# Second encoder layer multiplied into the query, key and value weights, with the whole batch in the front of the kernel

## The chip, the cores and the metric

The kernel runs on one NeuronCore of a Trainium2 chip. The metric is the device time of one execution in microseconds (us). "Span" is the time from the first to the last instruction that the profiler recorded; the execution's own time is a little longer.

## The reference

Two encoders (one for a real, one for an imaginary part, `er` and `ei`) turn 512 samples of 256 features into 4 nodes of 512 features each; 8 complex attention heads of width 64 run over the 4 nodes of a sample; the result is projected, goes through a complex matrix per node (`int_W`), a sum over node pairs weighted with the cosine of their phase difference, a normalisation, a complex measurement, a last layer, a norm and GELU. Cut to what matters:

```python
def enc(W1, b1, g, be, W2, b2):
    h = gelu(_ln(x @ W1.T + b1, g, be))
    return (h @ W2.T + b2).reshape(B, N, D)            # N, D = 4, 512; h has 256 features
sr, si = enc(er_...), enc(ei_...)
qr, kr, vr = (heads(sr @ W.T + b) for W, b in ((Wq_r, bq_r), (Wk_r, bk_r), (Wv_r, bv_r)))
qi, ki, vi = (heads(si @ W.T + b) for W, b in ((Wq_i, bq_i), (Wk_i, bk_i), (Wv_i, bv_i)))
ar = qr·kr + qi·ki;  ai = qi·kr - qr·ki                # per sample and head, 4 x 4
w = softmax(sqrt(ar**2 + ai**2 + 1e-08) * HD ** (-0.5))
out_r, out_i = w @ vr, w @ vi
attn_r, attn_i = out_r @ Wo_r.T + bo_r, out_i @ Wo_i.T + bo_i
R = attn_r @ int_Wr[n].T - attn_i @ int_Wi[n].T;  I = attn_r @ int_Wi[n].T + attn_i @ int_Wr[n].T
sup = sum over i, j of cos(phase(i, j)) * strength[i, j] * (R, I)[j]; then norm, measurement, post layer
```

## The kernel before, in words

The batch is worked in two halves of 256 samples. `timeline()` writes out one list of steps, and TensorE, ScalarE, VectorE and GpSimd each walk it in that order with code of their own; a semaphore per kind of result joins them. Each result tile of TensorE is one of 8 PSUM banks, taken in rotation in the order of the list: `begin(key)` (on TensorE) waits until the tile that stood 8 places earlier has been read by the engine that empties it. So an engine that empties tiles in list order holds TensorE back when it has something long ahead of one.

- `enc`, `encT` (lines 520, 531): first layer, layer norm, transpose and GELU for all 512 samples; result `hT`.
- `nodes` (545, per half and part): the second layer as plain f32 products, 64 matmuls of 256 columns for each half. ScalarE (742) and VectorE (977) each pass over every result and write it as a high and a low part (S), in the format `fp32r`.
- `k`, `q` (473, in `products`): projections with the three-product scheme high x high, high x low, low x high; 48 matmuls of 512 columns for each pair of heads `c` and each of k and q, in each half; the weights are split by ScalarE (717) and GpSimd (1261). ScalarE (755 to 776) and VectorE (991, 992, 1009) empty them in pieces of 64 partitions.
- `score` (578): per pair of heads and half 64 matmuls with 128 contraction rows, 32 output columns and 64 moving columns, four column groups of the array in turn. ScalarE squares (789), GpSimd adds the two parts and masks the wanted samples (1270, 1273), VectorE reduces to `diag` (1018).
- `turn`, `softmax`, `turn_back` (589, 803, 1032 to 1051, 598, 1056, 1059): one softmax for all heads of the half, spread to block-diagonal weights PR in one product with a mask.
- `value` (473): 192 split matmuls per half; `score`, `turn` and `softmax` lie among them. `mix` (629): 64 x 128 tiles with 64 moving columns.
- `attn_out` (647): 128 f32 matmuls of 512 columns per half in pairs of 64 contraction rows; emptied by ScalarE (822) and VectorE (1080, 1081).
- `inter` (669): for each of 4 column tiles `et` two steps of 24 matmuls of 256 columns; ScalarE (835) and VectorE (1095, 1097) empty them. `cosines` (1108 to 1134) and `super` (399 to 408, 1151 to 1155) of a tile follow on VectorE, behind the emptying of the next `inter` step. Those of the last tile of half 0 come behind the emptying of `nodes` and of the first `k` of half 1.
- `meas`, `norm`, `amp`, `post`: the end; for half 0 they run among the last steps of half 1.

Weights come through `ring`, three slots of 1 MB, loaded by SyncE in the order of use (457). GpSimd adds the real and imaginary `int_W` of each `inter` step ahead of it (1247). The order around the change is only the list:

```python
        steps += [("mix", h, gp) for gp in range(G // 2)]
        steps += [("attn_out", h, 0), ("attn_out", h, 1)]
```

## Time and profile before

| | |
|---|---|
| median of 3 runs | 849.73 us (849.61 to 852.28) |
| the profiled execution: own time, span | 849.7 us, 847.9 us |
| TensorE busy, matmul instructions | 739.0 us (87%), 4536 |
| VectorE busy | 481.8 us (57%) |
| ScalarE busy | 241.8 us (29%) |
| GpSimd busy | 160.3 us (19%) |
| DMA | 53.23 MB, 63 GB/s on average |
| mean granted clock of TensorE | 0.945 |

The profile is one execution. The time lost or won has to be looked for along the chain of waits, which is followed back from the last instruction; a busy share averages over stages with different limits. TensorE's granted clock is 1.00 at 2.4 GHz and 0.50 at 1.2 GHz; a window's figure is a mean of the two. An f32 matmul of the program is two MATMUL instructions in the profile, a split (`fp32r`) one is one.

### The profile page before, as it was taken

Reading aid. Unit: us, or ns where it says so; the run is one execution under the profiler, and the core shown is the slowest. Engines: PE = TensorE matmul, PEld = TensorE weight load, DVE = VectorE, ACT = ScalarE, POOL = GpSimd, SP = SyncE. Lnnn points to the kernel's source line nnn. Section 1 sums busy time; section 2 is a strip of 40 time slices with the busy share of each in tenths; the row PEclk is TensorE's granted clock in tenths of the full one; section 3 lists DMA queues with packets and bytes.
Section 4 is the critical chain, followed back from the end, with each engine's and each line's share of the span. In section 5 each row is a group of like instructions: output and inputs, shape, how many; then the busy total and the mean of one; then the engine's idle time right before and its main releaser. Section 6 shows DMA issues by size and latency. Waiting matters only on the chain.

```text
span 847.9 us, 10681 instructions
## 1 busy us (share of the span) xinstructions
PE 739.0 (87%) x4536; PEld 575.4 (68%) x4536; DVE 481.8 (57%) x657; ACT 241.8 (29%) x389; POOL 160.3 (19%) x96
## 2 busy tenths in 40 slices
PE   4999999999998999735998999999999999772582
PEld 3878888788445888624786887886448888552451
DVE  4334343344111189999698443433221499999977
ACT  1554545404000212132517545213100211021133
POOL 0031332400002221002103335001003232105042
PEclk9999999999999999966999999999999999887787
DMA  5241111100302222211401112003003222100001
GB/s 216 86 164 49 51 51 50 51 1 2 100 1 99 100 100 100 99 49 51 148 1 50 61 41 100 1 2 100 1 5 145 99 100 100 49 1 1 12 26 49
DMA packets 8879, 53.23 MB, mean 63 GB/s; under 512 B 1152, under 2 KB 1280, under 8 KB 3328
## 3 DMA queue, kind: packets, MB, share of 16 engines
q1 hardware_dynamic: 6912, 45.99, 15.5%
q0 software_dynamic: 1200, 4.98, 1.8%
q10 hardware_dynamic: 720, 1.57, 0.5%
q8 instruction: 36, 0.59, 0.3%
q14 instruction: 11, 0.09, 0.0%
HBM read 51.49 MB, written 1.05 MB: 62 GB/s over the span
## 4 chain that ended last, share of the span: by engine, by line
PE 57%; DVE 31%; ACT 4%; issue 4%; POOL 3%; DMA 1%; POOLq 0%; DVEq 0%; ACTq 0%
PE bank L473 25%; PE bank L647 13%; PE bank L669 8%; PE bank L545 5%; PE bank L629 3%; DVE T L1122 3%; DVE T L404 2%; DVE T L399 2%; DVE T L1134 2%; DVE T L1127 2%; DVE T L1120 2%; DVE T L1133 2%; DVE T L1153 2%; DVE T L1128 1%; DVE T L406 1%
## 5 line engine op out<-in xcount | busy, mean ns | idle before, releaser
L669 PE MATMUL bank<-X,ring 128*128 128x256 f32 x512 | 113.1, 379 | 0.0
L647 PE MATMUL bank<-Y,ring 64*128 64x512 f32 x512 | 110.3, 589 | 0.0
L669 PEld LDWEIGHTS bank<-X,ring 128*128 128x128 f32 x512 | 97.3, 190 | 13.2
L647 PEld LDWEIGHTS bank<-Y,ring 64*128 64x128 f32 x512 | 49.4, 187 | 59.3 <-issue 59.3
L545 PE MATMUL bank<-hT,ring 128*128 128x256 f32 x256 | 63.1, 412 | 28.9 <-DVE T L1095 17.2
L1247 POOL TENSOR_TENSOR dw<-ring 128x1024 f32<-128x1024 f32 x18 | 47.6, 2644 | 209.2 <-DMA ring<-in_wint 191.1
L473 PE MATMUL bank<-Y_split,X_split 128*128 128x512 f32 x256 | 81.3, 396 | 3.7 <-DVE X_split L977 3.7
L545 PEld LDWEIGHTS bank<-hT,ring 128*128 128x128 f32 x256 | 52.9, 209 | 39.0 <-DVE T L1095 18.0
L473 PE MATMUL bank<-X_split 128*128 128x512 f32 x192 | 75.3, 392 | 0.0
L1009 DVE TENSOR_SCALAR T<-bank,col 64x512 f32<-64x512 f32 x64 | 48.0, 750 | 39.8 <-PE bank L473 38.1
L669 PE MATMUL bank<-X,dw 128*128 128x256 f32 x256 | 59.7, 387 | 4.9 <-issue 4.9
L1080 DVE SCALAR_TENSOR_TENSOR X<-bank,col,X 128x512 f32<-128x512 f32 x16 | 12.0, 751 | 89.5 <-ACT X L822 89.5
L473 PEld LDWEIGHTS bank<-Y_split,X_split 128*128 128x128 f32 x256 | 48.8, 190 | 14.9 <-DVE X_split L977 4.5
L669 PEld LDWEIGHTS bank<-X,dw 128*128 128x128 f32 x256 | 49.6, 194 | 13.6 <-issue 6.5
L1261 POOL TENSOR_TENSOR X_split<-ring,X_split 128x1024 fp32r<-128x1024 f32 x12 | 28.9, 2426 | 155.4 <-ACT X_split L717 155.4
L473 PE MATMUL bank<-Y_split,T_split 128*128 128x512 f32 x128 | 41.3, 399 | 3.4 <-ACT T L776 3.4
L473 PEld LDWEIGHTS bank<-X_split 128*128 128x128 f32 x192 | 36.5, 190 | 7.6
L977 DVE SCALAR_TENSOR_TENSOR X_split<-bank,col,Y_split 128x256 fp32r<-128x256 f32 x64 | 26.8, 476 | 24.8 <-ACT Y_split L742 24.8
L473 PE MATMUL bank<-Y_split,dw_split 128*128 128x512 f32 x128 | 40.3, 391 | 0.0
L473 PE MATMUL bank<-X_split,Y_split 128*128 128x512 f32 x128 | 40.1, 395 | 0.0
L822 ACT ACTIVATE X<-bank,col 128x512 f32<-128x512 f32 x16 | 11.0, 689 | 98.0 <-PE bank L647 98.0
L499 PE MATMUL bank<-Y,ring 128*128 128x256 f32 x64 | 19.8, 467 | 19.5 <-DVE X L1185 10.5
(176 smaller groups left out, 1191.9 us busy)
## 6 DMA issues: line engine op xcount, KB each, us to landing
ring<-in_wint SPq DMA_DIRECT2D x16, 1024.0 KB, 4.8
ring<-in_wqk SPq DMA_DIRECT2D x8, 1024.0 KB, 4.9
ring<-in_w2r SPq DMA_DIRECT2D x4, 1024.0 KB, 6.0
ring<-in_w2i SPq DMA_DIRECT2D x4, 1024.0 KB, 5.0
ring<-in_wo SPq DMA_DIRECT2D x4, 1024.0 KB, 5.0
T<-in_strength POOLq DMA_DIRECT2D x2, 2048.0 KB, 10.7
ring<-in_wvr SPq DMA_DIRECT2D x2, 1024.0 KB, 4.8
ring<-in_wvi SPq DMA_DIRECT2D x2, 1024.0 KB, 4.8
```

Source lines behind the costliest of these rows:

```text
L399: return eng.tensor_tensor(dst[:, k:N] if up else dst[:, 0:N - k], cc[:, o:o + N - k, :], s_ij, ALU.mult)
L473: mm = pe.matmul(dst, lhs[x], rhs[y], start=start and n == 0, stop=stop and n == 2)
L499: mm = pe.matmul(bank(("meas", h, op, q))[:, o * HB:(o + 1) * HB], lhs, rhs, start=k == 0 and o == 0, stop=k == KD - 1 and o == 1)
L545: mm = pe.matmul(bank(key)[:, d * HB:(d + 1) * HB], w[:, k, n % 2, d0:d0 + P], hT[:, e, k, h * HB:(h + 1) * HB], start=k == 0, stop=k == K ...
L629: mm = pe.matmul(bank(("mix", h, gp, 2 * cp + u))[:, at:at + 64], V[rows_, gg, c, x * P:(x + 1) * P], PR[rows_, c, gg, x * N:(x + 1) * N, ...
L647: mm = pe.matmul(bank(("attn_out", h, np_, et, r)), w[rows_, c % 2, x, et * P:(et + 1) * P], MX[rows_, x, c, np_ * 512:(np_ + 1) * 512], s ...
L669: mm = pe.matmul(bank(key)[:, n * HB:(n + 1) * HB], lhs, rhs, start=k == 0, stop=k == KD - 1)
L977: dve.scalar_tensor_tensor(S_node[1][:, e, 2 * dp + d, n], bank(key)[:, d * HB:(d + 1) * HB].rearrange("p (g b) -> p g b", g=G * NJ), bias ...
L1009: dve.tensor_scalar(dst, x, bb, None, ALU.add).then_inc(sem("qk_by_dve"), 1)
L1122: step(dve.tensor_tensor(U[:].rearrange("p r n b -> p r (n b)"), RI[:].rearrange("p r n b -> p r (n b)"), y0.unsqueeze(1).to_broadcast([P, ...
L1247: pool.tensor_tensor(d, part[0], part[1], ALU.add).then_inc(sem("dw_ready"), 1)
L1261: pool.tensor_tensor(split_ring[n % SPLITS][:, 1], split_source(n), split_ring[n % SPLITS][:, 0], ALU.subtract).then_inc(sem("w_lo_ready"), 1)
```

## The change

The second layer and the projections are both linear, so `(h @ W2.T + b2) @ W.T + b` is `h @ (W @ W2).T` plus a constant per node. The change forms the products of `W2` with the value weights (`Mv`, per node), then with the key and query weights (`M`), on TensorE in the three-product scheme, and the constants (`zv`, `z`) as f32 products with `b2`. `nodes` and its split results go. The merged weights contract over 256 features in place of 512, but there is one for each of 4 nodes.

- `V(n)` gives the values of node n for all 512 samples. VectorE adds the bias into three staging buffers, ScalarE's queue writes them to a tensor in DRAM (`values`, 8 MB), and SyncE's queue reads them back in 8 transfers of 1 MB, each into 32 partitions, once the room of the merged key and query weights is free (the first four when 4 of the 8 pieces have been split, the others when all have been).
- `qk(c, t, part)`: keys (t = 0) or queries (t = 1) of a pair of heads for the whole batch, from merged weights that ScalarE and GpSimd split ahead in pieces of 2048 elements. ScalarE empties the real part, VectorE the imaginary one, on all 128 partitions.
- `score(c)` covers the whole batch and now contracts over 64 rows: two row groups (one per head) by four column groups, two accumulated passes; 256 matmuls per pair of heads. On ScalarE, VectorE and GpSimd the results of `score(c - 1)` are taken ahead of those of `qk(c, 0, 0)`, which overwrite its inputs (`evictions_first`); on TensorE it is the other way round.
- A softmax per pair of heads (128 columns wide) and a block-diagonal spread of 4096 elements per pair (`spread`); `mix(c)` in 32 f32 matmuls of 128 x 128 for the whole batch, after the last score.
- From `attn_out` on the halves run as before; the last `cosines` and `super` of half 0 now stand among the steps of `attn_out` of half 1, and `square(0)`, `norm(0)` among those of `inter` of half 1. Weighting in `super` is one product over both parts. Three small `ssum` additions move from GpSimd to VectorE.

The core of the diff:

```diff
-    steps = [("enc",), ("encT",)]
+    steps = [("enc",), ("Mv", 0, 0), ("Mv", 0, 1), ("zv", 0), ("encT",), ("Mv", 1, 0), ("zv", 1), ("Mv", 1, 1), ("V", 0)]
+    for n in (2, 3):
+        steps += [("Mv", 0, n), ("Mv", 1, n), ("V", n - 1)]
+    steps += [("V", 3)]
+    for t in range(2):
+        for e in range(2):
+            steps += [("z", t, e)] + [("M", t, e, n) for n in range(N)]
+    for c in range(C):
+        steps += [("qk", c, 0, 0)]
+        if c:
+            steps += [("score", c - 1)]
+        steps += [("qk", c, 0, 1)]
+        if c:
+            steps += [("turn", c - 1)]
+        steps += [("qk", c, 1, 0)]
+        if c:
+            steps += [("turn_back", c - 1)]
+        steps += [("qk", c, 1, 1)]
+    steps += [("score", C - 1), ("mix", 0), ("turn", C - 1), ("mix", 1), ("turn_back", C - 1), ("mix", 2), ("mix", 3)]
...
+        steps += [("attn_out", h, 0)]
         if h:
             steps += [("cosines", h - 1, KD - 1)]
-        steps += [("k", h, 0)]
+        steps += [("attn_out", h, 1)]
         if h:
             steps += [("super", h - 1, KD - 1)]
-        steps += [("q", h, 0)]
-        if h:
-            steps += [("square", h - 1)]
-        steps += [("k", h, 1), ("q", h, 1)]
-        if h:
-            steps += [("norm", h - 1), ("rnorm", h - 1)]
-        steps += [("score", h, 0), ("k", h, 2), ("q", h, 2), ("score", h, 1), ("k", h, 3), ("q", h, 3), ("score", h, 2)]
-        steps += [("value", h, 0, 0), ("score", h, 3)]
-        steps += [("value", h, 0, g) for g in range(1, 3)]
-        steps += [("turn", h), ("softmax", h)]
-        steps += [("value", h, 0, g) for g in range(3, G)]
-        steps += [("value", h, 1, 0), ("turn_back", h)]
-        steps += [("value", h, 1, g) for g in range(1, G)]
-        steps += [("mix", h, gp) for gp in range(G // 2)]
-        steps += [("attn_out", h, 0), ("attn_out", h, 1)]
         for et in range(KD):
             steps += [("inter", h, et, 0)]
             if et:
                 steps += [("cosines", h, et - 1)]
+            if h and et == 0:
+                steps += [("square", 0)]
             steps += [("inter", h, et, 1)]
             if et:
                 steps += [("super", h, et - 1)]
+            if h and et == 1:
+                steps += [("norm", 0), ("rnorm", 0)]
...
+def evictions_first(steps):
+
+    out = list(steps)
+    for c in range(1, C):
+        i = out.index(("score", c - 1))
+        assert out[i - 1] == ("qk", c, 0, 0)
+        out[i - 1], out[i] = out[i], out[i - 1]
+    return out
...
+        def split_free(eng, sp):
+
+            if sp[0] == "Wt" and sp[1] != 2:
+                full(eng, ("M", 0, sp[2], 3, 1) if sp[1] else ("Mv", sp[2], 3, 1))
+
...
+                    ("M", 0, 1, 0): 18, ("M", 1, 0, 0): 20}.get(st, 0)
...
+        def merged_at(st):
+            if st == ("M", 1, 1, 0):
+                return 0
+            if st == ("qk", 0, 0, 0):
+                return 1
+            if st[0] == "qk" and st[3] == 1 and 2 * st[1] + st[2] + 2 < 2 * C:
+                return 2 * st[1] + st[2] + 2
+            return None
...
+                    values_out(sp)
+                    for h in range(HALVES):
+                        sp.wait_ge(sem("hl_lo_ready"), 4 * h + 4)
+                        for m in range(N):
+                            rows_ = vd[m, h * HB:(h + 1) * HB, :].rearrange("(g b) f -> b g f", b=32)
+                            sp.dma_start(V[32 * m:32 * m + 32, h * 8:(h + 1) * 8, :], rows_).then_inc(sem(f"in_v{h}"), 16)
...
+            def merge(key, e, n, hb, t):
                 begin(key)
-                pe.wait_ge(sem("supsq_ready"), h + 1)
-                for bt in range(2):
-                    for k in range(KD):
-                        mm = pe.matmul(bank(key)[:, 2 * bt:2 * bt + 2], ssq1[h][:, k, bt * P:(bt + 1) * P], ones[:, 0:2],
-                                       start=k == 0, stop=k == KD - 1)
+                for k in range(KD):
+                    lhs = [W2s[e][n][:, s, k * HID + hb * P:k * HID + (hb + 1) * P] for s in range(2)]
+                    rhs = [Wts[e][:, k // 2, s, (k % 2) * 512:(k % 2 + 1) * 512] for s in range(2)]
+                    mm = products(bank(key), lhs, rhs, k == 0, k == KD - 1)
                 mm.then_inc(sem("tile_full"), 1)
...
+                    for c in range(C):
+                        for k in range(KD):
+                            mm = pe.matmul(bank(key)[:, c * N:(c + 1) * N], w[:, k, c * P:(c + 1) * P], b2c[:, e, k, :],
+                                           start=k == 0, stop=k == KD - 1)
...
+                                mm = products(bank(key), [hT[:, x, e, hb, bt * P:(bt + 1) * P] for x in range(2)],
+                                              [Mv[n % 2][e][:, hb, x, :] for x in range(2)], hb == 0, hb == KH - 1)
...
+                                mm = products(bank(key), [w[:, x, e, n, hb, :] for x in range(2)],
+                                              [hT[:, x, e, hb, :] for x in range(2)], hb == 0, hb == KH - 1)
...
-                        out_ = bank(key).rearrange("p (g x f) -> p g x f", g=NJ, x=2)
+                    for gh in range(2):
+                        for x in range(2):
+                            begin(("score", c, gh, x))
+                        for g in range(8):
+                            for p_ in range(2):
+                                for x in range(2):
+                                    rows_ = slice(64 * x, 64 * x + 64)
+                                    for j in range(NJ):
+                                        at = ((gh * 8 + g) * NJ + j) * 32
+                                        mm = pe.matmul(bank(("score", c, gh, x))[32 * j:32 * j + 32, g * 64:(g + 1) * 64],
+                                                       KK[rows_, p_, at:at + 32], QQ[rows_, p_:p_ + 2, at:at + 32],
+                                                       start=p_ == 0, stop=p_ == 1)
+                                    if g == 7 and p_ == 1:
+                                        mm.then_inc(sem("tile_full"), 1)
...
-                                    mm = pe.matmul(out_[j * N * TB:(j + 1) * N * TB, g, x, :], K[c % 2][:, x, at:at + N * TB],
-                                                   Q[:, c % 2, x, :, at:at + N * TB], start=True, stop=True)
...
+                                    mm = pe.matmul(bank(key)[:, g * P:(g + 1) * P], V[:, gg, (2 * c + x) * P:(2 * c + x + 1) * P],
+                                                   PR[c][:, gg, x * N:(x + 1) * N, :], start=True, stop=True)
...
+            def spread(c):
+
+                if c == 0:
+                    full(dve, ("qk", 2, 1, N - 1, 1))
+                elif c == 3:
+                    full(dve, ("mix", 0, 1, 1, 1))
+                else:
+                    full(dve, ("qk", 3, 1, N - 1, 1))
+                dve.tensor_tensor(PR[c].rearrange("p g y b -> p (g y) b"), wk_[:, c, :].unsqueeze(2).to_broadcast([P, P, 32]),
+                                  msk[:, TB:].unsqueeze(1).to_broadcast([P, P, 32]), ALU.mult).then_inc(sem("prob_ready"), 1)
...
+                    if (c, t, part) == (3, 0, 0):
+                        spread(0)
...
+                    if c == 0:
+                        full(dve, ("score", C - 1, 1, 1))
+                        spread(1)
+                        spread(2)
```

How it moves instructions, at three places. The first is TensorE at the end of the front, from the last scores to the first projection (L569 scores, L598 mix, L579 and L585 the two transposes of a softmax, L615 `attn_out`), now:

```order
L569 MATMUL bank<-R 32x64 x256
L598 MATMUL bank<-R 128x128 x32
L579 MATMUL bank<-idn,R 128x128
L598 MATMUL bank<-R 128x128 x32
L585 MATMUL bank<-idn,R 128x128
L598 MATMUL bank<-R 128x128 x64
L615 MATMUL bank<-R,ring 128x512 x128
```

Before, the last softmax of a half lay among the value products, and nothing but `mix` (L629) stood between these and `attn_out`. Now it lies among the `mix` steps.

The second is VectorE at the same place (L990 reduces the last scores, L892 is `spread`, L1030 empties `mix`, L994 begins the last softmax), now:

```order
L990 TENSOR_REDUCE R<-sq 128x8x4 x4
L892 TENSOR_TENSOR R<-R,msk 128x4096 x2
L1030 COPY R<-bank 128x512 x4
L994 TENSOR_SCALAR R<-bank 128x128
L880 TENSOR_TENSOR R<-R 128x128
```

Two spreads stand between the last scores and the emptying of the first `mix`. Before, the one spread of a half (L1059) stood among the emptying of the value tiles.

The third is VectorE at the join of the halves, from the last rows of `super` of tile 2 of half 0. Before:

```order
L406 TENSOR_TENSOR T<-T 128x512
L408 TENSOR_TENSOR T<-T 128x256
L977 SCALAR_TENSOR_TENSOR X_split<-bank,col,Y_split 128x32x8 x32
L1108 SCALAR_TENSOR_TENSOR T<-T 128x1024
L1111 TENSOR_SCALAR T<-T 128x1024
```

And now:

```order
L1094 TENSOR_TENSOR R<-R 128x2x512
L1098 TENSOR_TENSOR R<-R 128x2x256
L1038 SCALAR_TENSOR_TENSOR R<-bank,col,R 128x512
L1039 SCALAR_TENSOR_TENSOR R<-bank,col,R 128x512
L1038 SCALAR_TENSOR_TENSOR R<-bank,col,R 128x512
```

The emptying of `nodes` (L977, 32 passes) stood there; now it is that of `attn_out` (L1038 and L1039, 8 passes) with `cosines` of the last tile (L1064 on) behind it.

## Rows read from the trace of the kernel before

**Rows 1.** The page: busy time per engine.

```profile
PE 739.0 (87%) x4536; PEld 575.4 (68%) x4536; DVE 481.8 (57%) x657; ACT 241.8 (29%) x389; POOL 160.3 (19%) x96
```

**Rows 2.** The chain of waits, merged: start us, us, what.

```profile
24.66 27.91 PE bank L545 x128
...
54.39 43.83 PE bank L473 x192
98.22 1.92 PE bank L578 x128
...
195.25 14.44 PE bank L629 x256
209.69 55.04 PE bank L647 x256
...
267.12 31.33 PE bank L669 x144
...
466.30 1.68 PE bank L483 x16
...
636.93 33.02 PE bank L669 x144
```

**Rows 3.** TensorE in order of time, 343 to 414 us.

```profile
343.17 7.07 PE L669 MATMUL bank<-X,ring 128*128 128x256 f32 x32
351.52 5.42 PE L545 MATMUL bank<-hT,ring 128*128 128x256 f32 x24 [1.28 <-DVE Y L1095]
364.66 7.29 PE L545 MATMUL bank<-hT,ring 128*128 128x256 f32 x24 [7.72 <-DVE T L1095]
381.40 5.72 PE L545 MATMUL bank<-hT,ring 128*128 128x256 f32 x16 [9.45 <-DVE T L1095]
396.93 16.83 PE L545 MATMUL bank<-hT,ring 128*128 128x256 f32 x64 [9.81 <-DVE X_split L977]
```

**Rows 4.** A window: us, PE PEld DVE ACT POOL busy (x), PEclk, DMA, GB/s.

```profile
397.00:402.00 5.00, 5.00 (x12) 4.01 (x13) 5.00 (x14) 0.84 (x2) 1.21 (x1) 0.50 0.01 3
```

**Rows 5.** VectorE in order of time, 381 to 396 us.

```profile
381.26 0.68 DVE L1097 TENSOR_TENSOR T<-sq,bank 128x512 f32<-128x512 f32 x1
381.86 3.69 DVE L399 TENSOR_TENSOR T<-T 128x768 f32<-128x768 f32 x6
...
389.25 1.23 DVE L404 TENSOR_TENSOR T<-Y,T 128x1024 f32<-128x1024 f32 x1
390.50 0.69 DVE L406 TENSOR_TENSOR T<-T 128x512 f32<-128x512 f32 x1
...
393.55 2.45 DVE L408 TENSOR_TENSOR T<-T 128x256 f32<-128x256 f32 x1
```

**Rows 6.** Start of the program, in order of time.

```profile
3.30 0.91 SPq L457 DMA_DIRECT2D ring<-in_w2r  x2
...
5.74 9.26 PE L520 MATMUL bank<-T 128*128 128x256 f32 x32 [5.74 <-DMA T<-in_xT]
...
20.57 3.44 PE L531 MATMUL bank<-idn,T 128*128 128x128 f32 x16 [5.57 <-DVE T L962]
...
45.08 4.69 POOL L1261 TENSOR_TENSOR X_split<-ring,X_split 128x1024 fp32r<-128x1024 f32 x2 [44.63 <-ACT X_split L717]
```

**Rows 7.** Loads of the ring, 0 to 60 us, from issue to landing.

```profile
DMA to landing us min/median/max: 4.8/6.0/11.0
```

**Rows 8.** TensorE in order of time, the last stage.

```profile
825.14 7.13 PE L700 MATMUL bank<-ring,X 128*128 128x512 f32 x16 [1.22 <-DVE X L1195]
```

**Rows 9.** Scores and softmax, 146 to 166 us, in order of time.

```profile
147.81 0.74 POOL L1270 TENSOR_TENSOR sq<-sq 128x256 f32<-128x256 f32 x1 [8.02 <-ACT sq L789]
...
159.66 0.42 DVE L1032 TENSOR_SCALAR T<-bank 128x256 f32<-128x256 f32 x1 [0.61 <-PE bank L589]
...
165.63 0.42 DVE L1051 TENSOR_TENSOR T<-T 128x256 f32<-128x256 f32 x1
```

**Rows 10.** VectorE groups by form: busy us, mean ns, idle ahead.

```profile
L1059 DVE TENSOR_TENSOR T<-T,msk 128x4096 f32<-128x4096 f32 x2 | 8.8, 4425 | 0.1
```

More of the change, by code:

```diff
@@ L160, in build, with loads_in_order @@
-def build(nc, out, xT, w1, w2r, w2i, wqk, wvr, wvi, wo, wint, mr, mi, wp, cols, rows, ident, mask, strength):
-    steps = timeline()
-    number, emptied, counts = {}, {}, {}
-    last_tile = {}
+def loads_in_order():
+    loads = [("W2", 0, 0), ("Wt", 2, 0), ("W2", 1, 0), ("Wt", 2, 1), ("W2", 0, 1), ("W2", 1, 1)]
+    loads += [("Wt", t, e) for t in range(2) for e in range(2)]
+    for h in range(HALVES):
+        loads += [("Wo", h, i) for i in range(2)]
+        loads += [("Wint", h, et, np_) for et in range(KD) for np_ in range(2)]
+    return loads + [("M", 0), ("M", 1), ("Wp",)]
@@ new lines, in splits_in_order, with build @@
+def splits_in_order():
+    order = [("W2", 0, 0), ("Wt", 2, 0, 0), ("Wt", 2, 0, 1), ("W2", 0, 1), ("W2", 1, 0), ("Wt", 2, 1, 0), ("Wt", 2, 1, 1), ("W2", 1, 1),
+             ("W2", 0, 2), ("W2", 0, 3), ("W2", 1, 2), ("W2", 1, 3)]
+    return order + [("Wt", t, e, j) for t in range(2) for e in range(2) for j in range(2)]
+def build(nc, out, vd, zd, xT, w1, w2r, w2i, wk, wq, wv, b2, wo, wint, mr, mi, wp, cols, rows, ident, mask, strength):
+    head, tail = front(), back()
+    steps = head + tail
+    evictions = evictions_first(head) + tail
+    number, emptied, counts, last_tile = {}, {}, {}, {}
@@ L199, in build @@
-    splits_half = len(splits) // HALVES
-    assert splits_half % SPLITS == 0
-    units, unit_at = [], {}
-    for st in steps:
-        if st[0] == "inter" or st == ("meas", 0):
-            for op in range(2 if st[0] == "meas" else 1):
-                unit_at[(st, op)] = len(units)
-                tile = ("meas", 1, op, 2) if st[0] == "meas" else (*st, 0)
-                units.append((st, op, number[tile]))
+    loads = loads_in_order()
+    load_at = {ld: n for n, ld in enumerate(loads)}
@@ L211, in build @@
+    splits = splits_in_order()
+    split_at = {sp: n for n, sp in enumerate(splits)}
+    units = [("inter", h, et, np_) for h in range(HALVES) for et in range(KD) for np_ in range(2)] + [("meas", 0), ("meas", 1)]
+    unit_at = {u: n for n, u in enumerate(units)}
     with ExitStack() as ctx:
@@ L366, in bank, with slot, loaded @@
+        def slot(ld):
+            at = load_at[ld] % SLOTS
+            return ring[:, at * SLOT:(at + 1) * SLOT]
+        def loaded(eng, ld):
+            eng.wait_ge(sem(f"slot{load_at[ld] % SLOTS}"), 16 * (load_at[ld] // SLOTS + 1))
         def bank(key):
@@ new lines, in _ @@
+                if s == "Mv":
+                    e, n = a
+                    for hb in range(KH):
+                        key = ("Mv", e, n, hb)
+                        dve.wait_ge(sem("mv_hi_ready"), emptied[number[key]][1])
+                        dve.tensor_tensor(Mv[n % 2][e][:, hb, 1, :], bank(key), Mv[n % 2][e][:, hb, 0, :], ALU.subtract).then_inc(sem("mv_lo_ready"), 1)
+                if s == "zv":
+                    (e,) = a
+                    full(dve, ("zv", e))
+                    dve.wait_ge(sem("in_bv"), 16)
+                    dve.tensor_tensor(zrow[0:N, e, :], bank(("zv", e))[0:N, :], zrow[0:N, e, :], ALU.add).then_inc(sem("zv_ready"), 1)
@@ L1061, in _ @@
[L1061 to L1072 removed]
+                    (c,) = a
```

1157 lines of the change are left out of this document (547 added, 610 removed).

## The prediction, made before the changed kernel had run

> **What bounds the kernel now.** The page first [rows 1]: TensorE is busy 739.0 of 847.9 us, VectorE 57%. Then the chain of waits [rows 2]: up to 298 us TensorE's stages follow each other with hardly a gap (projections, scores, mix at 195, attn_out at 209.7 for 55.0 us, inter from 267.1), then the chain runs through VectorE. So the front costs its matmuls, and the back costs VectorE. TensorE around the join of the halves [rows 3] shows what that does: inter of half 0 ends at 350.2, and the second layer of half 1, 128 instructions, takes until 413.8, or 62.3 us, while that of half 0 took 27.9 [rows 2]. It stands still for 7.7, 9.5 and 9.8 us. The pieces behind a stop are slow too: 24 instructions in 7.29 us and 16 in 5.72, where 0.218 us each would be 5.2 and 3.5, a loss of 2.1 and 2.2 us; the granted clock there is 0.50 [rows 4], the lower of its two levels. VectorE in the same stretch [rows 5] is never idle: it empties the last inter at 381.9 us and works on `super` of tile 2 until 396.0. It is late by one tile, and the second layer, whose every bank it has to empty, pays.
>
> **Part 1, the products of the front.** Split products: 768 for k and q and 384 for the values go; 192 (Mv), 384 (M), 192 (V) and 384 (qk) come. That is 1152 against 1152, 0.2283 us each (43.83 us for 192 [rows 2]), so 263 us on both sides: no gain there. What goes for good is the second layer, 27.9 us twice, and the stops at the join. What comes is z and zv, and stops inside the new front. I add it up along TensorE.
>
> Start. The first load of the ring was issued at 3.30 us [rows 6]; two more small loads stand ahead, so 4.2. Loads of that stretch landed 4.8 to 11.0 us after issue, median 6.0 [rows 7]. The first Mv needs the second one; I put it between 6.0 and 11.0, at 13.2 us, then about 1 us of ScalarE and two splits on GpSimd at 2.35 [rows 6]: TensorE starts at 19.2, idle since about 15.0 (enc ends as before [rows 6]). Mv 43.8, encT 3.4 [rows 6], V 43.8. zv is twice 8 instructions of 512 columns at 7.13 / 16 = 0.446 us [rows 8]: 7.1. That gives 117.3 us. z is 4 times 32 instructions with 4 moving columns; the nearest row has 2 columns, 16 in 1.68 us, 0.105 each [rows 2]: 13.4. M 87.7. Sum 218.4, and 2.0 for the clock behind the idle start (by the losses above): 220.4. All splitting, the bias, the staging of V and its way to DRAM I cost at nothing: V makes two tiles in 2.74 us, while VectorE needs 2 x 0.7 (0.68 for a bank of 512 columns [rows 5]); the writes are 8 MB under some 66 us; M gives each emptying engine 2.74 us or more for a tile. Without that cover the dearest would be GpSimd's splits: 20 of 2.35 and 8 merged ones of twice that, 85 us. The merged ones lie beside qk: two of 4.7 and 6.4 of masking in the 33 us of a pair.
>
> Keys and queries. The first pair of heads: 96 x 0.2283 = 21.9, at 242.3. From the second pair on, qk(c,0,1) on TensorE needs banks of qk(c,0,0), and these are emptied behind the scores of the pair before. A score tile goes through GpSimd at two passes of 0.74 [rows 9], some 1.6 us with the gaps, four tiles; half of the banks are full 1.9 us before the scores end. So VectorE comes free about 5.7 us behind the end of the scores, empties 0.75, and TensorE has lost 5.0 (it gets one tile of 1.4 in between, and waits again for the second on each side). The softmax is 6.4 us for 256 columns (159.66 to 166.05 [rows 9]); at 128 columns I take 5, hidden by a part of 5.5. Scores: 512 instructions per pair. Before, 128 took 1.92 us [rows 2], 15 ns each, four column groups side by side. Now there are eight tiles side by side. Lower bound 7.5 ns, as if two row groups doubled it; upper bound 56 ns, mix with two row groups of full width (14.44 us for 256 [rows 2]). I take 7.5, because row groups do run side by side in attn_out: 215 ns for 512 columns at 64 rows (55.04 / 256 [rows 2]) against 446 [rows 8]. So a pair costs 21.9 + 3.85 + 0.5 (transposes) + 5.0 + 2.0 (clock) = 33.3; the last one 4.4 more, since `spread(0)` (4.43 us [rows 10]) stands before the emptying: 346.6. The last scores: 0.9 for the last emptying and 3.85: 351.4.
>
> Mix. 8 tiles of 0.86 us (a 128 x 128 transpose in the trace is 3.44 / 16 = 0.215 [rows 6]; four to a tile) are 6.9 us a pair. VectorE sets the pace: reductions until +5.6 behind the last score, two spreads until +14.5, emptying of mix(0) from +15.2 (mix(1) can begin) to +17.3, softmax to +22.3, emptying of mix(1) to +25.1, `spread(3)` to +29.8, then mix(2). TensorE ends mix(3) at +37.4, where 27.6 would be its own work; 2.0 for the clock. attn_out starts at 390.8.
>
> **Part 2, the back.** attn_out 55.0 and 2.4 until inter begins, as before (267.12 - 264.73 [rows 2]): 448.2. I count from there. TensorE ends inter at +83.1 as before [rows 3]. attn_out of half 1 starts, but its fourth tile pair needs banks that VectorE empties at 381.94 - 267.12 = +114.8 [rows 5]; its `super` of tile 2 (7.4 until 389.25, then 4.2 for the merged weighting) ends at +126.3. The second half of attn_out begins with the first tile emptied behind it, +127.9, and takes 27.5; 2.0 clock, 2.4 join: inter of half 1 at +159.8, that is 608.0. `cosines` and `super` of the last tile, 30 us of VectorE, run under it. Here is the gain: in the trace before, half 1's whole second layer stood in this hole at 62 us; now attn_out does, which had its 55 us elsewhere. From inter of half 1 to the end was 847.9 - 636.9 = 211.0 [rows 2]; the small steps of one norm on VectorE (an estimate of 1.3) and three additions from GpSimd (3 x 0.42, as 256 columns take [rows 9]) come in, the merged weighting gives back 0.4 a tile: +1.0. Span 820.0.
>
> The profiled execution had 849.7 at a span of 847.9, and the median is 849.73, so I add 1.8: **822 us**, 27.9 (3.3%) less.
>
> **The rivals.** (1) *Scores run at the old rate*, 15 ns: issue and not array bounds them. 15.4 more, less 1.1 in three stops, since more of the masking then lies beside them: 834. For it: nothing in the trace packs eight tiles. Against it: 256 columns take 0.218 us, so 64 take 54 ns, and four instructions took 60 (1.92 us for 128), which is the array's pace and not that of issue.
> (2) *The stops inside the front are too short to bring the clock down*, or VectorE comes earlier: 12 us of clock less, 810. For it: the join at 265 us, 2.4 us idle, had no slow matmul behind it; against it, all stops of 7.7 us or more had.
> (3) *Slower than before: a small matmul with a row group costs far more than 15 ns.* Scores double in number, 2048 instructions against 1024, because the contraction went from 128 rows to 64. The change loses from 7.5 + 27.9 / 2.048 = 21 ns each on. The nearest row with row groups has 56 ns, though for full-width weights; at 30 ns, twice the old price, the time is 822 + 46 - 3 = 865. The Trainium skill (TensorE: Matmul & The Clock Gate, section "Wait — 56ns, not 53.3ns?") says that start-to-start of matmuls never drops below about 25 ns however small they are; by that the scores would be 51 us and the time 855. The 15 ns of the trace are below this floor, so here the measurement decides against it.
> (4) *The values come back from DRAM late.* The second four loads can start at about 308 us and are wanted at 355. At 4.8 us each they land by 328. They fill 32 partitions each, which no row shows; at four times the duration, 77 us, mix would wait 30, of which VectorE's pace hides 8 at best: about 844 to 852, no change.
>
> **How the numbers follow.** Forecast 822: 0.50, with 808 to 830 of its own (landing of the first loads, stops of 3 to 7 us, clock). Rival 1: 0.24 (826 to 840). Rival 2: 0.14 (800 to 815). Rival 3: 0.08. Rival 4: 0.04. The range 802 to 840 leaves out rivals 3 and 4 and the tails. A measurement here can tell a change from none from about 0.3% (2.5 us). Faster 0.88, same 0.04, slower 0.08.
>
> **What would show it.** 512 score instructions of a pair in about 3.9 us (rival 1: 7.7); TensorE idle some 5 us behind each of them with VectorE's reduction as the releaser, 9 at the last pair; clock 0.5 behind; the first split product at 19, qk at 220, attn_out at 391 and 531, inter of half 1 at 608; no hole where the second layer stood. It is wrong if M or V wait for splits or staging, if `qk` waits for the merged weights' low part, or if mix waits for a DMA.

## The result: 2.8% slower

The changed kernel takes 874.84 us (median of 4 runs, 872.85 to 875.88), the kernel before 850.87 (849.61 to 852.28): the ratio is 1.028, with a 95% interval of 1.025 to 1.031. The forecast was 822.0, faster, with a range of 802 to 840. The profiled execution has a span of 873.8 us.

### The profile page after: what moved, and what is told of

Its sections match the earlier page's. It is cut to its first block, busy times and chain, and to the rows that moved or that the text cites. A ratio compares the mean times of both kernels' runs of the same rounds, so it can differ in the third digit from the quotient of the medians.

```text
span 873.8 us, 11743 instructions
## 1 busy us (share of the span) xinstructions
PE 731.2 (84%) x5192; PEld 564.4 (65%) x5192; DVE 451.8 (52%) x542; ACT 198.8 (23%) x262; POOL 184.1 (21%) x96
## 4 chain that ended last, share of the span: by engine, by line
PE 57%; DVE 29%; issue 7%; ACT 3%; POOL 2%; DMA 1%; SPq 0%; POOLq 0%; DVEq 0%; ACTq 0%
PE bank L454 31%; PE bank L615 10%; PE bank L636 7%; PE bank L569 3%; DVE R L385 3%; PE bank L598 3%; DVE R L1092 2%; DVE R L1073 2%; DVE R L1080 2%; DVE R L1079 2%; PE bank L528 2%; DVE R L1072 2%; DVE R L1075 2%; DVE R L892 2%; DVE R L1090 1%
## 5 line engine op out<-in xcount | busy, mean ns | idle before, releaser
L454 PE MATMUL bank<-R_split 128*128 128x512 f32 x1008 | 244.1, 404 | 7.9 <-ACT R L762 3.5
L454 PEld LDWEIGHTS bank<-R_split 128*128 128x128 f32 x1008 | 195.8, 196 | 53.1 <-issue 9.6
L615 PE MATMUL bank<-R,ring 64*128 64x512 f32 x512 | 116.9, 615 | 15.2 <-DVE R L1049 7.3
L636 PE MATMUL bank<-R,ring 128*128 128x256 f32 x512 | 113.1, 379 | 0.0
L636 PEld LDWEIGHTS bank<-R,ring 128*128 128x128 f32 x512 | 97.3, 190 | 13.2
L1183 POOL TENSOR_TENSOR R<-ring 128x1024 f32<-128x1024 f32 x18 | 49.9, 2777 | 256.1 <-DMA ring<-in_wint 237.6
L615 PEld LDWEIGHTS bank<-R,ring 64*128 64x128 f32 x512 | 53.5, 196 | 77.4 <-issue 76.0
L1196 POOL TENSOR_TENSOR R_split<-ring,R_split 128x1024 fp32r<-128x1024 f32 x20 | 47.1, 2384 | 130.2 <-ACT R_split L691 130.2
L475 PE MATMUL bank<-R,ring 128*128 128x256 f32 x128 | 37.2, 454 | 36.9 <-DVE R L401 22.2
L569 PE MATMUL bank<-R 64*32 64x64 f32 x2048 | 30.0, 279 | 43.5 <-issue 42.6
L636 PE MATMUL bank<-R 128*128 128x256 f32 x256 | 59.8, 388 | 4.9 <-issue 4.9
L636 PEld LDWEIGHTS bank<-R 128*128 128x128 f32 x256 | 49.6, 195 | 13.4 <-issue 6.5
L475 PEld LDWEIGHTS bank<-R,ring 128*128 128x128 f32 x128 | 29.1, 231 | 43.5 <-issue 26.9
L569 PEld LDWEIGHTS bank<-R 64*32 64x32 f32 x2048 | 26.4, 129 | 47.6 <-issue 46.3
L990 DVE TENSOR_REDUCE R<-sq 128x32 f32<-128x256 f32 x16 | 6.7, 420 | 96.2 <-POOL sq L1212 96.2
L966 DVE COPY R<-bank 128x512 f32<-128x512 f32 x16 | 11.1, 692 | 81.2 <-PE bank L454 81.2
L1038 DVE SCALAR_TENSOR_TENSOR R<-bank,col,R 128x512 f32<-128x512 f32 x16 | 12.0, 748 | 53.7 <-ACT R L798 53.6
L598 PE MATMUL bank<-R 128*128 128x128 f32 x256 | 34.5, 305 | 3.5 <-DVE R L1030 3.5
L598 PEld LDWEIGHTS bank<-R 128*128 128x128 f32 x256 | 34.1, 221 | 3.8 <-DVE R L892 3.7
## 6 DMA issues: line engine op xcount, KB each, us to landing
R<-values SPq DMA_DIRECT2D x8, 1024.0 KB, 15.3
```

The source lines that it names most:

```text
L454: mm = pe.matmul(dst, lhs[x], rhs[y], start=start and n == 0, stop=stop and n == 2)
L475: mm = pe.matmul(bank(("meas", h, op, q))[:, o * HB:(o + 1) * HB], lhs, rhs, start=k == 0 and o == 0, stop=k == KD - 1 and o == 1)
L569: mm = pe.matmul(bank(("score", c, gh, x))[32 * j:32 * j + 32, g * 64:(g + 1) * 64], KK[rows_, p_, at:at + 32], QQ[rows_, p_:p_ + 2, at:at ...
L598: mm = pe.matmul(bank(key)[:, g * P:(g + 1) * P], V[:, gg, (2 * c + x) * P:(2 * c + x + 1) * P], PR[c][:, gg, x * N:(x + 1) * N, :], start ...
L615: mm = pe.matmul(bank(("attn_out", h, np_, et, r)), w[rows_, c % 2, x, et * P:(et + 1) * P], MX[h][rows_, c, x, np_ * 512:(np_ + 1) * 512] ...
L636: mm = pe.matmul(bank(key)[:, n * HB:(n + 1) * HB], lhs, rhs, start=k == 0, stop=k == KD - 1)
```

## The profile after

The page, with the lines that answer to [rows 1]; below it the clock by slice, and the DMA queue of the instructions (packets, MB, share):

```profile
PE 731.2 (84%) x5192; PEld 564.4 (65%) x5192; DVE 451.8 (52%) x542; ACT 198.8 (23%) x262; POOL 184.1 (21%) x96
...
PEclk9999999999985979586899999997999999886787
...
q8 instruction: 41, 0.67, 0.3%
```

TensorE is busy 8 us less than before and VectorE 30 us less, yet the span is 26 us longer. So the time went into idle stretches. The clock says where: slices 12 to 20 (240 to 437 us), with digits down to 5, are keys, queries, scores and mix. The chain of waits finds the place (start us, us, what); it answers to [rows 2]:

```profile
19.28 13.92 PE bank L454 x48
...
119.55 3.47 PE bank L528 x32
123.01 23.52 PE bank L454 x96
...
254.65 5.36 issue
262.04 7.29 issue
...
341.61 7.79 issue
351.48 7.24 issue
...
443.44 55.18 PE bank L615 x256
501.01 31.33 PE bank L636 x144
...
630.30 30.70 PE bank L615 x128
663.38 33.02 PE bank L636 x144
```

First product 19.28 (forecast 19.2), z at 119.55 (117.3), then attn_out at 443.4 where 390.8 was forecast. From there on the forecast holds again: inter of half 0 to inter of half 1 is 162.4 us (forecast 159.8), the rest 210.4 (212.0). **The whole miss lies in front of 443 us**, and four long pieces of "issue", 5.36 to 7.79 us, stand there: in them TensorE waits for nothing that the profile shows. TensorE in order of time around the scores of pair 0 and pair 1 (L569; start, us, count, in brackets the idle time before and its releaser):

```profile
252.99 1.66 PE L569 MATMUL bank<-R 64*32 64x64 f32 x145
260.00 2.04 PE L569 MATMUL bank<-R 64*32 64x64 f32 x127 [5.36 <-issue]
269.33 2.05 PE L569 MATMUL bank<-R 64*32 64x64 f32 x128 [7.29 <-issue]
272.78 1.83 PE L569 MATMUL bank<-R 64*32 64x64 f32 x112 [1.41 <-issue]
276.38 2.90 PE L454 MATMUL bank<-R_split 128*128 128x512 f32 x6 [1.76 <-ACT R L762]
...
301.19 1.88 PE L569 MATMUL bank<-R 64*32 64x64 f32 x170
304.76 1.54 PE L569 MATMUL bank<-R 64*32 64x64 f32 x128 [1.69 <-issue]
308.60 2.05 PE L569 MATMUL bank<-R 64*32 64x64 f32 x128 [2.30 <-issue]
312.06 1.53 PE L569 MATMUL bank<-R 64*32 64x64 f32 x86 [1.40 <-issue]
315.29 2.90 PE L454 MATMUL bank<-R_split 128*128 128x512 f32 x6 [1.70 <-ACT R L762]
```

Three things are to be seen. The matmuls come in pieces of 127 or 128 whose borders have nothing to do with the code (a bank gets 128 instructions and two banks fill at a time, so a border of the code would be 256 behind the start, not 145 or 170). Behind each piece TensorE stands still for 1.4 to 2.3 us in pair 1, and twice for 5 to 8 in pair 0. And pair 2 is like pair 0 (7.79, 7.24, 1.96), pair 3 like pair 1 (1.91, 1.40, 1.47, 1.41). All 13 stops make 42.6 us. What pairs 0 and 2 share is the reload of the values, four loads of 1 MB each; the DMA view of 250 to 276 us and, below it, of 301 to 314:

```profile
DMA  7789999999999999999999999999992200000000
...
q8 instruction: 4, 0.07, 1.1%
...
R<-values SPq DMA_DIRECT2D x2, 1024.0 KB, 19.6
```

```profile
DMA  0000200000000020000000000010000000000100
...
q8 instruction: 4, 0.07, 2.1%
```

**Theory A**, then: TensorE runs out of instructions. They come in blocks through the DMA engines, a block holds 128 small matmuls with their 128 weight loads, and TensorE uses one up in 1.5 to 2 us while the next needs 3.45 to 3.9; when 1 MB loads fill the DMA engines, it needs 9.3 (from 260.00 to 269.33). **Theory B**: the 64x32 matmul with a row group is itself slow or stops the array, wherever the DMA stands. **Theory C**: VectorE's emptying makes the loss.

## The experiments

Where no ratio is given, the time is that of a single run.

### Moving the reload

```diff
                     for h in range(HALVES):
                         sp.wait_ge(sem("hl_lo_ready"), 4 * h + 4)
+                        full(sp, ("score", 2 * h, 1, 1))
```

> Edit: the four loads that bring the values of half 0 back are issued behind the last score tile of pair 0 (before: while pair 0 is scored), those of half 1 behind the last score tile of pair 2. Everything else stays. Theory A (TensorE's small matmuls come in pieces of 128 and then wait for instructions, and that wait grows from 1.4 us to 5 to 8 us when the 1 MB reloads fill the DMA engines): the gaps of pairs 0 and 2 (5.36, 7.29, 1.41 and 7.79, 7.24, 1.96) all fall to 1.4 to 2.3, some 20 us go, 855 us (850 to 860). Theory B (the small matmul with row groups is itself slow to start, whatever the DMA does): gaps stay, 875. Theory C (VectorE's stops made the miss): 875.

Measured 854.54 us, ratio to before 1.0029 (1.0004 to 1.0053): in ten runs this one line takes back 20.3 us, nearly all of the loss. TensorE in pair 0 and at pair 2:

```profile
252.98 2.88 PE L570 MATMUL bank<-R 64*32 64x64 f32 x272
258.08 1.47 PE L570 MATMUL bank<-R 64*32 64x64 f32 x128 [2.22 <-issue]
261.54 1.83 PE L570 MATMUL bank<-R 64*32 64x64 f32 x112 [1.98 <-issue]
...
332.84 1.49 PE L570 MATMUL bank<-R 64*32 64x64 f32 x127 [1.91 <-issue]
336.13 2.04 PE L570 MATMUL bank<-R 64*32 64x64 f32 x128 [1.80 <-issue]
```

There are eleven stops with 19.9 us in place of 13 with 42.6, none above 2.22. The borders of the pieces stay where they were: the first piece, 272, is the 145 and the 127 of the changed kernel without the stop between them. The opposite move brings them to another pair:

```diff
                         sp.wait_ge(sem("hl_lo_ready"), 4 * h + 4)
+                        if h == 0:
+                            full(sp, ("qk", 2, 0, 1, 1))
```

> Edit: the reload of half 0 is issued when the first two nodes' keys of pair 2 are done, that is right before TensorE scores pair 1, in place of pair 0; the reload of half 1 stays at pair 2. Theory A: the long gaps go along with the transfer: pair 0 gets gaps of 1.4 to 2.3, pair 1 gets one or two of 5 to 8 in place of 1.7, 2.3 and 1.4; the time stays at 870 to 880. Theory B and C: gaps as in the changed kernel.

Measured 878.99 us. Pair 0 now has 1.75 and 1.98, and pair 1 has the long ones, three of them where one or two were expected:

```profile
289.11 1.88 PE L571 MATMUL bank<-R 64*32 64x64 f32 x170
295.07 2.11 PE L571 MATMUL bank<-R 64*32 64x64 f32 x128 [4.08 <-issue]
304.46 2.06 PE L571 MATMUL bank<-R 64*32 64x64 f32 x128 [7.29 <-issue]
312.85 1.53 PE L571 MATMUL bank<-R 64*32 64x64 f32 x86 [6.33 <-issue]
```

The long stops go where the transfer goes. B and C explain neither run.

### What a small matmul costs

```diff
-                        for g in range(8):
-                            for p_ in range(2):
-                                for x in range(2):
+                        for x in range(2):
+                            for g in range(8):
+                                for p_ in range(2):
```

> Edit: the score matmuls of the upper and the lower 64 rows are not issued in turn; all of the one bank first, then all of the other, so never more than four tiles side by side. Same count. If the eight tiles side by side give speed, the pieces of 128 take longer than now (1.54 us at the full clock, 2.04 at the lower): up to 3.1 and 4.1 us. If the issue of a small matmul bounds them, they stay at 1.5 to 2.05. The gaps stay in either case: by theory A as many (every 128 instructions) and as long, by theory B (changing the row group costs) they would go.

Measured 873.4 us, so no difference that one run can show, and that is the lesson. Side by side, the eight tiles did give speed: the same 170 instructions take 2.49 us here (14.6 ns each) and 1.88 in the changed kernel (11.1 ns). But each piece that grew took nearly as much from the stop behind it: busy 48.3 and stops 27.5 us, 75.8 in all where it was 30.0 and 42.6, or 72.6. The expectation was wrong there: the stops stayed neither as many nor as long, they shrank.

```profile
301.25 2.49 PE L569 MATMUL bank<-R 64*32 64x64 f32 x170
304.96 9.46 PE L569 MATMUL bank<-R 64*32 64x64 f32 x342 [1.22 <-issue]
315.80 8.50 PE L454 MATMUL bank<-R_split 128*128 128x512 f32 x24 [1.38 <-ACT R L762]
```

342 instructions without a visible stop in 9.46 us are 27.7 ns each, or 3.5 us for 128. At the lower clock (0.50 in this stretch) the array alone needs 3.23 us for 127 (in pair 0), nearly all that the supply leaves it. While the work of 128 instructions is shorter than their supply, it does not set the time of a stretch; the number of instructions does.

### Half the instructions

```diff
-                            for p_ in range(2):
+                            for p_ in range(1):
...
```

This leaves out the products with the imaginary part of the keys, so the output is another.

> Leaves out half of the score matmuls: each product of a pair takes only the real part of the keys, so the output is another. 1024 instructions in place of 2048 in all. Theory A: half as many gaps, one or two per pair in place of three to five, the reload's long ones still 5 to 8 us; the scores' stretch shrinks from 72.6 us to some 36; 835 to 845 us. Theory B (a wait that belongs to a bank or a pair of heads): as many gaps as now, only the pieces between them shorter; 860 to 867.

Measured 834.45 us. Four stops are left (5.54, 1.53, 7.57, 1.72 us), one in each pair, and the four stretches of scores make 29 us in place of 72.6; the time lies just below A's 835 to 845, the stretches below A's 36, and both speak against B, which had 860 to 867 us and as many stops as before.

### The kernel before, with the same run of instructions

No row groups and no reload of values; only a long run of small matmuls:

```diff
-                        for g in range(NJ):
+                        for g in 4 * list(range(NJ)):
```

> The kernel before, not the change: each group of its score matmuls (128 rows deep, no row groups) is issued four times over into the same place, so 512 instructions stand in a row where 128 did, eight times in all. Theory A (supply of instructions: the first 150 to 270 are at hand, after that 128 per 3.45 us): two or three stops per score with no releaser, some 1.5 us each (3.45 less 128 x 0.015 = 1.9) and longer where ring loads run; 8 scores cost 5.8 + 3 to 5 us each more: 920 to 935. Theory B (the row groups of the change make the stops): no stops, 8 x 5.8 more: 890 to 900.

Measured 933.88 us, where A had 920 to 935 and B 890 to 900. TensorE in the third score stage of half 0, and the queue:

```profile
167.88 2.54 PE L578 MATMUL bank<-T 128*32 128x64 f32 x167
171.45 1.99 PE L578 MATMUL bank<-T 128*32 128x64 f32 x128 [1.03 <-issue]
175.18 1.99 PE L578 MATMUL bank<-T 128*32 128x64 f32 x128 [1.74 <-issue]
179.18 1.47 PE L578 MATMUL bank<-T 128*32 128x64 f32 x89 [2.01 <-issue]
```

```profile
q8 instruction: 60, 0.98, 0.4%
```

The kernel before stops just the same, in the same pieces, once 512 stand in a row where 128 did. The time is 83 us more for 3072 matmuls, so 27 ns each, where the pieces run at 15. So row groups don't cause the stops. The instruction queue moved 0.98 MB in place of 0.59: 0.39 MB for 6144 instructions (3072 matmuls, 3072 weight loads) is 64 bytes each, and 24 packets more, so a packet of 16 KB holds 256: 128 matmuls and 128 weight loads, which is the piece.

### Weaving the scores among products

If supply is the limit, small matmuls should lie among large ones. In these kernels the keys get a second buffer, and the scores of a pair lie among the products of the next pair's keys. First in the finest grain, seven calls (14 instructions) behind each product, with the reload where the change has it, then with it moved, then with two spreads ahead of VectorE's last reductions:

```diff
-        KK = R3[:, 0:4096].rearrange("p (e q) -> p e q", e=2)
+        KKs = [R3[:, at:at + 4096].rearrange("p (e q) -> p e q", e=2) for at in (0, 10240)]
...
+                                    goal = 128 * (product - 12) // 18
+                                    while sent < min(goal, 256):
...
+                                        smalls(c - 1, *small[sent])
+                                        sent += 1
...
+                        if (c, gh, x) == (C - 1, 0, 0):
+                            spread(1)
+                        if (c, gh, x) == (C - 1, 1, 0):
+                            spread(2)
```

The last four lines belong to the third kernel alone. The emptying engines follow the new order (not shown).

> Edit: for pairs 0 to 2 the score matmuls are no longer one block; seven of them (14 instructions) follow each product of the next pair's keys, from the thirteenth product on, so 512 lie over 36 products. The keys get a second buffer, so their emptying no longer waits for the scores. Count of instructions unchanged; the reload of the values stays where the change has it. Theory A (instruction supply, about 3.4 us per 128 small matmuls with their weight loads, 5 to 9 more while a reload runs): a quiet woven stretch of 36 products and 512 small matmuls takes 14 to 17 us, where one after the other took 8.2 + 12.4 and a stop; those under a reload still stand still for 10 us or so in all; 840 to 855 us. Theory B (a small matmul with a row group costs its 27 ns wherever it stands): 36 products and 512 small ones take 8.2 + 13.8 = 22 us in each pair, 868 to 875; if the switch between full and small tiles drains the array, more than that.

> The woven scores, and the reload moved as in the earlier experiment, behind the scores of pair 0 and pair 2. Theory A: all three woven stretches at 14 to 17 us, no stop behind them but that of the spread: 3 times 6 us less than with the reload moved alone and about 5 for the clock, 825 to 833 us against 852 of the kernel before. Theory B: 845 to 852.

> As the one before, and VectorE makes spread(1) and spread(2) (4.4 us each) while TensorE does the last scores, ahead of its reductions, in place of behind them. Both theories: the stop of 3.5 us before the second mix stage and part of the low clock in mix go, 3 to 6 us less than the one before: 820 to 829.

Measured 892.6, 869.79 (ratio 1.023, 1.021 to 1.026) and 866.76 us (1.019, 1.017 to 1.021). All three are slower than the kernel before; the first two missed A's figures by 37 us and B's by 18, and the third lies 38 above the 829 that either theory allowed it. Only the difference that the spreads make, 3.0 us, came as expected. The second of them, TensorE:

```profile
297.18 0.34 PE L463 MATMUL bank<-R 64*32 64x64 f32 x14
297.45 0.49 PE L567 MATMUL bank<-R_split 128*128 128x512 f32 x1
297.87 0.34 PE L463 MATMUL bank<-R 64*32 64x64 f32 x14
298.14 0.50 PE L567 MATMUL bank<-R_split 128*128 128x512 f32 x1
```

No woven stretch of this kernel has a stop: supply no longer limits it. But a product with 14 small ones takes 0.695 us, where 0.228 + 14 x 0.0112 is 0.385. Two changes of tile shape cost 0.31, so 0.155 each, 72 of them per pair. Something else came along: the first transpose of the softmax now stood right behind the scores, and TensorE waited 4.31 us at each pair for VectorE. In the first of the three kernels, each of the two woven stretches under a reload had a stop (1.85 us in pair 0, 2.16 in pair 2); behind it the granted clock was 0.50 and the rest of the stretch ran at 1.115 us per product with its 14. That makes most of the 23 us between the first kernel and the second.

So the grain had to be coarser: four pieces of 128 instructions, both transposes one step later, and the ring's loads held until the last scores are done.

```diff
-                                    goal = 128 * (product - 12) // 18
+                                    goal = 64 * sum(product >= at for at in (12, 22, 32, 42))
...
+                if ld == ("Wo", 0, 0):
+                    full(sp, ("score", C - 1, 1, 1))
```

> As the one before, but the score matmuls lie in four pieces of 128 instructions behind the products 12, 22, 32 and 42 of the next pair's keys, in place of 14 behind each product; both transposes of the softmax stand one step later; the loads of the output projection and of inter wait until the last scores are done. A theory for the weaving's loss: each change between full products and 64x32 tiles costs TensorE some 0.15 us (a product with 14 small ones took 0.695 us, where 0.228 + 14 x 0.0112 is 0.385), 72 changes a pair; the supply was no longer the limit, as no stop was left. Then four pieces cost 36 x 0.228 + 512 x 0.0112 + 8 x 0.155 = 15.2 us in place of 24.9, and 128 instructions per 4.0 us stay below what the supply gives (128 per 3.45): stops under 1 us in each pair. With the transposes' three stops of 4.3 us gone and 5 us less in the last scores: 815 to 828. Rival: the 0.31 us belong to a product beside small tiles whatever their grouping, or the supply stalls again in pieces of 128: stretches of 19 us or more, 835 or more.

Measured 823.15 us, ratio 0.966 (0.964 to 0.969). TensorE in the woven stretch of pair 2:

```profile
313.07 1.48 PE L465 MATMUL bank<-R 64*32 64x64 f32 x128
314.48 2.60 PE L569 MATMUL bank<-R_split,ring_split 128*128 128x512 f32 x10
317.01 1.49 PE L465 MATMUL bank<-R 64*32 64x64 f32 x128
318.43 2.60 PE L569 MATMUL bank<-R_split,ring_split 128*128 128x512 f32 x10
320.96 1.49 PE L465 MATMUL bank<-R 64*32 64x64 f32 x128
```

128 in 1.41 us are 11.0 ns each, with no stop at 128 instructions per 3.94 us: the small matmul is cheap once its instructions are there, which is the end of theory B. The stretch of pair 0 has one stop of 0.89 us, but that of pair 1 has one of 3.50, while the reload of half 0 is still running: more than the "under 1" that was expected. And the last scores, which are woven with nothing, wait 7.03 us under the reload of half 1. Several things changed at once here. Of the 43.6 us against the third kernel, the trace gives 24 to the grain (the three woven stretches took 24.7 us each and now make 50.4 together), 12.9 to the three stops of 4.31 at the transposes, and some 5 to the products behind them, which had run at the lower clock.

The same in 18 pieces of 28 tells whether it was the changes that cost:

```diff
-                                    goal = 64 * sum(product >= at for at in (12, 22, 32, 42))
+                                    goal = 256 * sum(product >= at for at in range(12, 48, 2)) // 18
```

> The coarse weave, but in 18 pieces of 28 instructions behind every second product in place of four of 128. If a change between full and small tiles costs 0.155 us: 36 x 0.228 + 512 x 0.0112 + 36 x 0.155 = 19.5 us per woven stretch (the four pieces: 14.4 and 0.9 of stop at most), three of them, so 835 to 840. If the cost belonged to the number of small matmuls and not of changes: 15 or 25 us.

Measured 833.22 us, just below the 835 to 840 that a cost of the change gave.

```profile
251.44 0.44 PE L465 MATMUL bank<-R 64*32 64x64 f32 x28
251.82 0.73 PE L569 MATMUL bank<-R_split 128*128 128x512 f32 x2
252.48 0.44 PE L465 MATMUL bank<-R 64*32 64x64 f32 x28
```

Two products and 28 small ones take 1.035 us (251.44 to 252.48 and so on), so a change costs (1.035 - 0.457 - 0.314) / 2 = 0.13 us: a little less than forecast, but a cost of the change and not of the count. The Trainium skill (TensorEngine Tiling (Array Packing), section "Key Properties") says that changing the tiling mode drains TensorE. The runs agree with that in that each change costs time, 0.13 to 0.155 us. In the trace the weight loads of a new shape start only with its first matmul (both at 252.48, with the load side idle for 0.37 us before); that this is a drain is not shown beyond that.

Last, the scores of pair 3 woven with the first four mix tiles:

```diff
-    steps += [("score", C - 1), ("mix", 0), ("turn", C - 1), ("mix", 1), ("turn_back", C - 1), ("mix", 2), ("mix", 3)]
+    steps += [("wmix",), ("mix", 0), ("turn", C - 1), ("mix", 1), ("turn_back", C - 1), ("mix", 2), ("mix", 3)]
...
+                        for item in small[64 * part:64 * part + 64]:
+                            smalls(C - 1, *item)
+                        mixed(0, 0, gh, x)
```

> As the coarse weave, and the scores of the last pair are woven in four pieces with the first four mix tiles of half 0. Theory A: the gaps of the last scores (some 1.7, 2.0 and 1.7 us) shrink below 1 each, and the clock stays up in mix: 3 to 6 us less than the coarse weave. Rival (switching costs what the supply gives back): no difference.

Measured **816.72 us**, ratio 0.960 (0.958 to 0.962): 35 us below the kernel before and 58 below the changed one. It is 6.4 us below the coarse weave, just above the 3 to 6 that were expected. The two short stops are gone; the long one under the reload of half 1 is left, which the "below 1 each" had not allowed for:

```profile
350.58 0.52 PE L478 MATMUL bank<-R 64*32 64x64 f32 x17 [6.09 <-issue]
```

## Why the prediction was wrong, step by step

**The products**: right. The first pair, from 225.70 to 247.6, took the forecast 21.9.

**The start**: nearly right. First product at 19.28 (19.2); z at 119.55 (117.3); the keys of pair 0 at 225.7 (220.4). The 2.0 us for the clock were meant for the idle start, and that cost about this much: the first 48 products took 13.92 us where 0.228 each would be 11.0. Not foreseen was the lower clock behind z: three of the four M blocks took 23.3 to 23.5 us in place of 21.9, 4.6 us in all. z itself took 3.47 us for 32 (3.35).

**The scores**: this is the step that failed. The 3.85 us of a pair (512 instructions at 7.5 ns) were 21.6, 12.4, 24.4 and 14.2 us, 72.6 in all where 15.4 stood, so 57 us. Of this, 15 are the array's own pace: busy time is 30.0 us, 11 to 12 ns an instruction at the full clock and 16 at the lower. Rival 1 (15 ns, 834 us) covers that part, though not by its reason: the eight tiles do run side by side, they just give 1.3 times and not twice the speed. The other 42.6 us are stops for instructions, a wait that the forecast put at nothing and that no rival had.

The bounds of the price, 7.5 and 56 ns, held what was measured: 24 and 28 ns in the two quiet stretches, 35 ns in the mean. What was wrong was to take the price of a small matmul from a run of 128. The trace of before never had more than 128 of its score instructions in a row, and a run of 512 has another price. Rival 3 had put the break-even at 21 ns and 865 us on 30 ns, with a chance of 0.08; its place came true and its price nearly, but its mechanism, a cost of the row group, did not. The Trainium skill (TensorE: Matmul & The Clock Gate, section "Wait — 56ns, not 53.3ns?") has a floor of about 25 ns from start to start. The 855 us that the prediction got from it lie 20 below the measured time, nearer than its own 822; but it is no floor here, as 11.0 ns (128 in 1.41 us) shows, so that nearness is chance.

**The stops behind the scores**: too long. Forecast 5.0, 5.0 and 9.4 us; measured 1.76 and 1.70, and 1.78 + 4.48 at the last. The 1.7 us ended with ScalarE's emptying (L762) and not, as forecast, with VectorE; for VectorE the wait was 0.16 us, six products on. GpSimd and VectorE had done most of their part while TensorE waited for instructions (the first reductions of pair 1 stand at 308.0 and 309.5, its last piece at 312.06). That gave back 9.7, a gift of the step that failed. With the coarse weave they are gone as well, since the next products have free banks.

**Mix and its tail**: right in length, 38.0 us from the last score (39.4), partly by luck. TensorE waited 3.46 us where the forecast had 9.8, and its mix matmuls took 34.5 us where it had 27.6 and 2.0 for the clock: the granted clock was 0.71 and 0.72 in the first two stages, and slow matmuls filled the time that VectorE needed.

**The back**: right; attn_out of half 1 stood in VectorE's hole as forecast, with stops of 7.32 and 6.01 us.

**The values from DRAM** (rival 4): right that these loads could be slow, 15.3 us median from issue to landing, between the 4.8 and the four times that. Four of them run at once and keep the DMA engines busy at some 200 GB/s together; whether that rate comes from the 32 partitions or from the layout in DRAM, no run tells. Mix never waited for them. Their harm was elsewhere: they kept the instructions away, which costs 20 us (874.8 against 854.5).

The sum: 5.3 (start) + 57.2 (scores) - 9.7 (stops behind them) - 1.4 (mix) + 1.2 (what is left over: clock and small items) = 52.6 us at attn_out. The +2.6 and -1.6 of the back nearly cancel, and 822 + 52.6 is within a microsecond of the measured time.

What stays open: how far ahead instructions are held. The piece before the first stop had 118 to 272 instructions, and no run here tells what sets it. That the stops grow while the 1 MB loads run is shown by moving the loads; that the block then waits behind them in the DMA engines is the reading of it, and how the engines share between the two was not tried.

## What to carry to other kernels

Count the instructions per microsecond of a stage before you make its matmuls smaller: here a long run of small ones gets 128 matmuls with their weight loads per 3.45 us at best, whatever the array could do. A unit price that a trace shows for a short run is no price for a run four times as long. Where many small matmuls are needed, lay them among large ones, in pieces of a hundred or more, since each change of tile shape costs too, and keep large transfers out of that time.

## What the runs showed of the hardware that was not expected

- An instruction takes 64 bytes and comes in blocks of 16 KB by DMA; a quiet stretch gets a block per 3.45 to 4.0 us, so 27 ns or more per small matmul with its weight load in a long run, in the changed kernel and in the one before alike.
- Four 1 MB loads into 32 partitions each raised a stop for instructions from 1.3 to 2.3 us up to 4 to 8 (3.50 in the coarse weave).
- Eight 64x32 tiles side by side: 11.0 to 11.1 ns an instruction at the full clock, against 14.6 ns for the same with row groups apart.
- A change between full products and 64x32 tiles: 0.13 to 0.155 us.
- Stops of 1.69 and 2.30 us between dense pieces stood before a fall of the clock: in pair 1 the granted clock is 1.00 at 304.76 (1.54 us for 128) and 0.50 at 308.60 (2.05 us for 128), and still 0.50 in the 6 products at 315.29, which took 2.90 us where 0.228 each would be 1.4. In the kernel before with 512 in a row, stops of 1.03 to 2.01 us between pieces of 1.99 left it at 1.00.
